# Seven block products in place of eight for the value projection of a perceiver kernel's second pass

**Profiler page.** How to read it: one execution, slowest core, us unless ns; L and a number is a source line. 1 busy time by engine, 2 the same in 40 slices (tenths; PEclk the granted TensorE clock), 3 DMA queues, 4 the chain that set the end, 5 groups by cost and what they waited for, 6 DMA issues and landing times.

```text
span 2872.9 us, 56876 instructions
## 1 busy us (share of the span) xinstructions
PE 2843.7 (99%) x22890; PEld 1377.0 (48%) x22890; DVE 2030.1 (71%) x2470; ACT 1832.1 (64%) x3012; POOL 27.8 (1%) x38
## 2 busy tenths in 40 slices
PE   8999999999999999999999999999999999999999
PEld 4544444444444444454444444444444434455444
DVE  8677777777777777768777777777777777367541
ACT  5676666666666666677666666666666664363640
POOL 0000000000000000000000000000000000000110
PEclk9999999999999999999999999999999999999999
DMA  4200000000000000112000000000000003302630
GB/s 177 102 31 30 29 29 29 29 29 29 29 29 29 29 29 30 45 60 74 30 29 29 29 29 29 29 29 29 29 29 29 30 1 97 103 1 84 239 133 30
DMA packets 29563, 139.19 MB, mean 48 GB/s; under 512 B 3488, under 2 KB 3488, under 8 KB 21280
## 3 DMA queue, kind: packets, MB, share of 16 engines
q1 hardware_dynamic: 29472, 137.92, 13.7%
HBM read 135.81 MB, written 2.10 MB: 48 GB/s over the span
## 4 chain that ended last, share of the span: by engine, by line
PE 98%; DVE 1%; ACT 1%; issue 0%; DMA 0%; ACTq 0%; DVEq 0%
PE ps L1364 62%; PE ps L1425 16%; PE ps L1523 14%; PE ps L1459 1%; PE ps L1393 1%; PE ps L1401 1%; PE ps L729 1%; PE ps L750 1%; PE ps L738 1%; ACT arena L1071 0%; PE ps L1356 0%; PE ps L1437 0%; PE ps L1471 0%; DMA arena<-in_x 0%; DVE ps L1274 0%
## 5 line engine op out<-in xcount | busy, mean ns | idle before, releaser
L1364 PE MATMUL ps<-arena 128*128 128x256 f16 (+1 forms) x11088 | 1820.9, 320 | 1.6 <-ACT arena L520 1.1
L1071 ACT ACTIVATE arena<-ps,arena 128x512 f32<-128x512 f32 x2048 | 1239.4, 689 | 644.2 <-PE ps L1523 633.8
L1364 PEld LDWEIGHTS ps<-arena 128*128 128x128 f16 x11088 | 1046.5, 98 | 836.9 <-issue 262.6
L1333 DVE TENSOR_TENSOR arena<-arena 128x2048 f32<-128x2048 f32 x504 | 1152.4, 2286 | 324.0 <-ACT arena L1071 323.5
L1425 PE MATMUL ps<-arena 128*32 128x512 f32 x4096 | 493.9, 598 | 4.2 <-DVE arena L1277 3.7
L1523 PE MATMUL ps<-arena 32*128 32x512 f16 x6144 | 429.7, 377 | 2.0 <-ACT arena L1071 1.6
L1261 DVE TENSOR_TENSOR arena<-ps,arena 128x512 f32<-128x512 f32 x248 | 171.3, 691 | 126.9 <-PE ps L1425 126.9
L1425 PEld LDWEIGHTS ps<-arena 128*32 128x32 f32 x4096 | 106.6, 109 | 264.5 <-issue 260.1
L1523 PEld LDWEIGHTS ps<-arena 32*128 32x128 f16 x6144 | 116.0, 92 | 234.4 <-issue 94.0
L1123 DVE SCALAR_TENSOR_TENSOR arena<-arena 128x1024 f16<-128x1024 f32 x128 | 155.5, 1217 | 7.2 <-ACT arena L937 7.2
L937 ACT ACTIVATE arena<-arena 128x1024 f16<-128x1024 f32 x128 | 137.7, 1078 | 0.0
(11 more groups left out here) (98 smaller groups left out, 843.4 us busy)
## 6 DMA issues: line engine op xcount, KB each, us to landing
arena<-in_ctx_t SPq DMA_DIRECT2D x64, 1024.0 KB, 4.8
arena<-in_wqkv_t SPq DMA_DIRECT2D x24, 512.0 KB, 4.1
arena<-in_wg_t SPq DMA_DIRECT2D x22, 512.0 KB, 3.5
arena<-in_wu_t SPq DMA_DIRECT2D x22, 512.0 KB, 4.6
arena<-in_wd_t SPq DMA_DIRECT2D x22, 512.0 KB, 4.8
arena<-in_wkv_t SPq DMA_DIRECT2D x16, 512.0 KB, 12.1
arena<-in_wq_t SPq DMA_DIRECT2D x8, 512.0 KB, 10.3
arena<-in_wproj_t SPq DMA_DIRECT2D x8, 512.0 KB, 3.5
```

The source lines that it names most:

```text
L1071: nc.scalar.activation(probs_of(s, u)[:, j], ps[:, SCORES + j, :], ACT.Exp, scale=rs_key[b][:, t, head:head + 1]).then_inc(probs_ready, 1)
L1333: ins = nc.vector.tensor_tensor(acc, acc, p_flat, ALU.add)
L1364: return nc.tensor.matmul(dst, left[a](d), right[b_](d), start=(i == 0), stop=last_item)
```

**Starting point.**

| | before |
|---|---|
| time, median of 3 | 2874.94 us |
| the profiled execution's own time | 2874.72 us |
| its span in the profile | 2872.9 us |
| TensorE (PE) busy | 2843.7 us, 99% |
| VectorE (DVE) busy | 2030.1 us, 71% |
| ScalarE (ACT) busy | 1832.1 us, 64% |
| granted TensorE clock | 1.0 |
| chain that ended last: PE | 98% |
| L1364 MATMUL (the split float16 products) | 1820.9 us, x11088 |
| L1425 MATMUL (exponentials by values) | 493.9 us, x4096 |
| DMA | 139.19 MB, mean 48 GB/s |

**Task.**

```python
# x: 512 x 1024, context: 8192 x 1024, 32 heads of 32
q = x @ Wq.T;  k_raw = context @ Wk.T;  v_raw = context @ Wv.T
q = q.reshape(b, n, 32, 32).transpose(0, 2, 1, 3)
kv = jnp.concatenate([k_raw, v_raw], axis=-1).reshape(b, m, 32, 32, 2)
k = kv[..., 0].transpose(0, 2, 1, 3)
v = kv[..., 1].transpose(0, 2, 1, 3)
q = _rmsnorm(q);  k = _rmsnorm(k)
attn = softmax(einsum('bhnd,bhmd->bhnm', q, k) * 32 ** -0.5)
out = einsum('bhnm,bhmd->bhnd', attn, v)
...
x = x + cross_attention(layernorm(x), context)
x = x + self_attention(layernorm(x));  x = x + ffn(layernorm(x))
```

**Change tried.** In the second pass each chunk's 256 x 1024 by 1024 x 512 value product is cut into two halves along each dimension and computed from seven products of 128 x 512 by 512 x 256 blocks, where eight such blocks made it up. Sums of blocks of the context are made on VectorE in the first pass, in float32, for the chunk three stages ahead, and kept in DRAM; so are the split context chunks. In the second pass the split context is loaded back, and the sums are loaded and split in the place where the context was. The weights' block sums are made in stages 0, 1, 2 and 29. The results of the seven products are combined by four VectorE operations and one ScalarE copy, which replace two ScalarE copies of the values. The seven products stand in step 0 (one), step 1 (three), step 2 (one, behind the exponentials-by-values product) and step 3 (two). The reciprocal roots of the keys' sums move from step 3 to step 4, and the sums go through bank OUTS + 1. The first self-attention weights are split in six other stages, and two of the eight after the cross-attention. The context's scale for the split is 16 where it was 64. In the first pass four stages instead of two stand ahead of the loop.

```diff
+CTX_SCALE = 16.0
+KV_PROD = CTX_SCALE * W_SCALE
...
-        wkv = [pair(32 * p, 32, 2 * KW) for p in range(PASSES)]
+        wkv = [pair(0, 32, 2 * KW), pair(32, 16, KW)]
+        VH = KW // 2
+        PLAIN = {"B11": 0, "B21": 1, "B22": 2}
+        MIXED = {"T1": 0, "T3": 1, "T4": 2, "T2": 3}
+        v_plain = [region(48 + 7 * d, 3, F16).rearrange("p (s o c) -> p s o c", s=2, c=VH) for d in range(DC // 2)]
+        v_mixed = [region(51 + 7 * d, 4, F16).rearrange("p (s o c) -> p s o c", s=2, c=VH) for d in range(DC // 2)]
+        v_raw = region(76, 4).rearrange("p (j k c) -> p j k c", j=2, c=VH)
+        ctx_sums_out = region(212, 8).rearrange("p (k d m) -> p k d m", d=DC // 2, m=P)
+        mixed_hl = [region(at_, 4, F16).rearrange("p (k d m) -> p k d m", d=DC // 2, m=P) for at_ in (76, 166)]
+        product1 = region(170, 1)
...
+        wqkv_of_d = [region(at_, 4, F16).rearrange("p (s c) -> p s c", s=2) for at_ in (16, 20, 24, 120, 124, 28, 32, 36)]
+        wqkv = [None, pair(48, 32, D), pair(166, 32, D)]
+        wproj = pair(16, 32, D)
...
+        K_SLOT, V_SLOT, SA_SLOT = 16, 17, 15
+        wkv_halves = wkv_t.rearrange("(j d p) c -> d p j c", j=2, p=P)
+        for d in range(DC // 2):
+            w_jobs.append((wkv_halves[d][:, :, 1024:1024 + KW], wkv[1][0][:, d::DC // 2], wkv[1][1][:, d::DC // 2], K_SLOT))
...
+        HEAD = 4
+        V_STAGES = (0, 1, 2, NCH - 3)
+        K_STAGES = {(3, 1): 0, (3, 5): 1, (NCH - 4, 1): 2, (NCH - 4, 5): 3}
+        SA_STAGES = {(NCH + 1, 1): 0, (NCH + 2, 1): 1, (NCH + 3, 1): 2, (STAGES - 3, 4): 3, (STAGES - 3, 6): 4,
+                     (STAGES - 2, 1): 5}
...
+        def sums_bank(s, b, p):
+
+            if mixed(s, p):
+                return WORK + 1 - b if isinstance(s, int) and s in (NCH, BACK_STAGE) else OUTS + 1
+            return task_bank(SUMS, b)
...
         def self_attention_and_ffn_act(act, split_w, ln_hi):
+            split_w(W_SA + 6)
+            split_w(W_SA + 7)
...
+            def park(c, b):
+
+                sp.wait_ge(ctx_split, c * 2 + 2)
+                if not isinstance(c, int) or c < NCH:
+                    at_least(sp, ctx_parked, c * 16 - 48)
+                    sp.dma_start(ctx_park[bass.ds(c, 1)].rearrange("c p x -> (c p) x"), region(120 + 8 * b, 8, F16))\
+                        .then_inc(ctx_parked, 16)
+                sp.wait_ge(ctx_sums_made, c * 4 - 8)
+                at_least(sp, ctx_sums_parked, c * 16 - 48)
+                sp.dma_start(sums_park[bass.ds(c % NCH if isinstance(c, int) else c, 1)].rearrange("c p x -> (c p) x"),
+                             region(212, 8)).then_inc(ctx_sums_parked, 16)
...
+            def load_parked(c, chunk, b):
+
+                sp.wait_ge(p3_p4_ready, c - NCH - 1)
+                sp.wait_ge(ctx_parked, 16 * (NCH - 3))
+                at_least(sp, ctx_hl_loaded, c * 16 - 16 * (NCH + 3))
+                sp.dma_start(region(120 + 8 * b, 8, F16), ctx_park[bass.ds(chunk, 1)].rearrange("c p x -> (c p) x"))\
+                    .then_inc(ctx_hl_loaded, 16)
...
+            with sp.Fori(0, (NCH - 8) // 2) as i:
+                for b in range(2):
+                    load_ctx(i * 2 + (8 + b), i * 2 + (8 + b))
+                    park(i * 2 + (7 + b), 1 - b)
...
+            def sums_hi(c, half):
+
+                if not (isinstance(c, int) and c == NCH):
+                    act.wait_ge(ctx_sums_loaded, c * 16 - 16 * NCH)
+                    act.wait_ge(p3_p4_ready, c - NCH)
+                else:
+                    act.wait_ge(ctx_sums_made, 4 * (NCH - 2))
+                at = (slice(None), slice(2 * half, 2 * half + 2))
+                nc.scalar.activation(mixed_hl[0][at], sums_of_ctx(c)[at], ACT.Copy, scale=CTX_SCALE).then_inc(mixed_hi, 1)
...
+            def product1_out(r, b):
+
+                act.wait_ge(p1_ready, r + 1)
+                at_least(act, c11_out, r)
+                nc.scalar.activation(product1, ps[:, WORK + b, 0:VH], ACT.Copy, scale=1.0 / KV_PROD).then_inc(p1_out, 1)
...
-                    if u in (2, 4) and there(s, 1):
+                    if u in (2, 4) and there(s, 1) and not mixed(s, p):
                         at_least(act, pv_done, s * GP)
                         value_copy(s + 1, 1 - b, u // 2 - 1)
...
+                    if u == 0 and mixed(s, p):
+                        product1_out(s + 1 - NCH, b)
...
-                    if u in (4, 6) and there(s, 3):
+                    if u in (4, 6) and p == 0:
                         ctx_hi(s + 3, 1 - b, u // 2 - 2)
+                    if isinstance(s, int) and s == NCH - 2 and u in (0, 2):
+                        sums_hi(NCH, u // 2)
+                    if u in (4, 6) and mixed(s, p) and there(s, 2):
+                        sums_hi(s + 2, u // 2 - 2)
...
+            def ctx_combination(c, k):
+
+                dve.wait_ge(ctx_loaded, (c + 1) * 16)
+                if not isinstance(c, int) or c >= 4:
+                    dve.wait_ge(ctx_sums_parked, c * 16 - 48)
+                if isinstance(c, int) and c == NCH + 1:
+                    dve.wait_ge(mixed_split, 2)
+                out_ = ctx_sums_out
+                if k == 0:
+                    ins = nc.vector.tensor_tensor(out_[:, 0], ctx_block(1, 0), ctx_block(1, 1), ALU.add)
+                elif k == 2:
+                    ins = nc.vector.tensor_tensor(out_[:, 2], ctx_block(0, 0), ctx_block(1, 0), ALU.subtract)
+                elif k == 1:
+                    dve.wait_ge(ctx_sums_made, c * 4 - 11)
+                    ins = nc.vector.tensor_tensor(out_[:, 1], out_[:, 0], ctx_block(0, 0), ALU.subtract)
+                else:
+                    dve.wait_ge(ctx_sums_made, c * 4 - 9)
+                    ins = nc.vector.tensor_tensor(out_[:, 3], ctx_block(0, 1), out_[:, 1], ALU.subtract)
+                ins.then_inc(ctx_sums_made, 1)
...
+            def sums_lo(c, half):
+
+                dve.wait_ge(mixed_hi, c * 2 - 2 * NCH + half + 1)
+                at = (slice(None), slice(2 * half, 2 * half + 2))
+                nc.vector.scalar_tensor_tensor(mixed_hl[1][at], sums_of_ctx(c)[at], CTX_SCALE, mixed_hl[0][at], ALU.mult,
+                                               ALU.subtract).then_inc(mixed_split, 1)
...
+            def v_combinations(d):
+
+                b11, b12, b21, b22 = [v_raw[:, j, k] for j in range(2) for k in range(2)]
+                dve.wait_ge(v_plain_hi, 2 * d + 2)
+                nc.vector.scalar_tensor_tensor(v_plain[d][:, 1, 0], b11, W_SCALE, v_plain[d][:, 0, 0], ALU.mult, ALU.subtract)
+                v_stepped(nc.vector.scalar_tensor_tensor(v_plain[d][:, 1, 1:3], v_raw[:, 1], W_SCALE, v_plain[d][:, 0, 1:3],
+                                                         ALU.mult, ALU.subtract))
+                v_stepped(nc.vector.tensor_tensor(b11, b12, b11, ALU.subtract))
+                v_stepped(nc.vector.tensor_tensor(b12, b22, b12, ALU.subtract))
+                v_stepped(nc.vector.tensor_tensor(b22, b22, b11, ALU.subtract))
+                nc.vector.tensor_tensor(b21, b21, b22, ALU.subtract).then_inc(v_mixed_made, 1)
...
+            def quarters(b):
+
+                return values[1 - b].rearrange("p t (k c) -> p (t k) c", c=VH)
+
+            def work_halves(b):
+                return ps[:, WORK + b, :].rearrange("p (k c) -> p k c", c=VH)
+
+            def c11_and_u2(s, r, b):
+
+                dve.wait_ge(p2_p6_ready, r + 1)
+                dve.wait_ge(p1_out, r + 1)
+                dve.wait_ge(pv_done, s * GP)
+                nc.vector.scalar_tensor_tensor(quarters(b)[:, 0::3], work_halves(1 - b), 1.0 / KV_PROD,
+                                               product1.unsqueeze(1).to_broadcast([P, 2, VH]), ALU.mult,
+                                               ALU.add).then_inc(c11_out, 1)
+
+            def u4_and_u3(r, b):
+
+                dve.wait_ge(p5_p7_ready, r + 1)
+                dve.wait_ge(c11_out, r + 1)
+                nc.vector.scalar_tensor_tensor(quarters(b)[:, 1:3], work_halves(b), 1.0 / KV_PROD,
+                                               quarters(b)[:, 3].unsqueeze(1).to_broadcast([P, 2, VH]), ALU.mult,
+                                               ALU.add).then_inc(u4_u3_out, 1)
+
+            def c22(r, b):
+
+                dve.wait_ge(u4_u3_out, r + 1)
+                nc.vector.scalar_tensor_tensor(quarters(b)[:, 3], work_halves(b)[:, 0], 1.0 / KV_PROD, quarters(b)[:, 2],
+                                               ALU.mult, ALU.add).then_inc(c22_out, 1)
+
+            def c12_and_c21(r, b):
+
+                dve.wait_ge(p3_p4_ready, r + 1)
+                dve.wait_ge(c22_out, r + 1)
+                nc.vector.scalar_tensor_tensor(quarters(b)[:, 1:3], work_halves(1 - b), 1.0 / KV_PROD, quarters(b)[:, 1:3],
+                                               ALU.mult, ALU.add).then_inc(c12_c21_out, 1)
...
+                    if u == 4 and mixed(s, p):
+                        c12_and_c21(s + 1 - NCH, b)
```

(167 more changed lines are left out.)

176 lines of the change are left out of this document (125 added, 51 removed).

**Forecast.** The prediction took TensorE, 98% of the chain that ended last, to bound the kernel: 2874.9 us, less 39.7 for columns, plus 19 for waits and 2 for weight splits and loads, gives 2856 us, range 2840 to 2872.

**Effect.** Change in run time: -0.62%.

The changed kernel takes 2857.09 us (median of four runs, 2856.12 to 2857.89) against 2874.98 us before: a ratio of 0.9938, 95% interval 0.9921 to 0.9955, 17.9 us less. The forecast was 2856 us. The profiled execution took 2856.32 us, its span is 2854.5 us, 18.4 us shorter than the span before.

The account below looks back on a forecast made before the run.

Parts of the forecast that it names:

- Columns: Second-pass value products: 84 matmuls of 256 for 48 of 512, 1.24 us less a stage, 39.7 us in all.
- The wait before the key sums are turned: After step 2's product, TensorE waits about 0.4 us a stage for two VectorE combinations and a copy, some 1.7 us.
- The wait of the keys in step 4: In step 4 the keys wait 0.2 us a stage for VectorE's last combination, which stands behind an addition of exponentials.
- Step 0 fits behind the exponentials: In step 0, 16 exponentials-by-values matmuls (1.9 us) and 12 of 114 ns fit where four exponentials take 2.75 us.
- The first pass costs nothing: First-pass block sums load VectorE by at most 4 x 0.69 us a stage; its 71% leaves room, so no cost.
- Around the seams: Two weight splits after the cross-attention, and later weight loads behind them, cost perhaps 2 us.

**Why the prediction was right, and where its terms were off.**

**The main cause.** The kernel is 17.9 us faster because TensorE, 99% busy before and after, has an eighth fewer columns in the second pass's value products. By start-to-start times that is 10.77 us down to 9.59 us a chunk, 1.18 us, or 37.8 us over 32 chunks. About half of it is given back, because the results have to be combined on VectorE between products: 0.46 us in each second-pass stage (14.7 us), and some 5 us in the stages where the passes or parts of the kernel meet. With an equal number of columns simply left out of the old kernel, and no combination at all, it took 2833.3 us, 41.6 us less than before.

**The total: right to 1 us, by luck in part.** The forecast was 39.7 us taken off, 19 us given back in waits and 2 us where the parts of the kernel meet. Measured are 37.8, 14.7 and about 5 us. The waits came out 4 us smaller, the columns gave 2 us less and the seams cost 3 us more, and these errors cancel.

**Columns: right, slightly high.** The forecast was 39.7 us from 225 ns for 512 columns and 114 ns for 256; the changed kernel shows 37.8. Half-width matmuls keep almost their whole rate: 9.59 us for 84 is 114 ns each. The Trainium skill, on its page "TensorE: Matmul & The Clock Gate" in the section "Back-to-back issue gap", gives, for an isolated matmul, 518 cycles for 512 columns and 262 for 256 at the full clock, 216 and 109 ns. By that, two half-width matmuls cost barely more than one of full width; the trace agrees on this ratio, but both sizes take about 4% longer here (225 and 114 ns), and the measurement decides.

**The wait before the key sums are turned: right in place, 0.31 us where about 0.4 was forecast.** TensorE must turn (transpose) the key sums, and VectorE copies them out only behind its two combinations of the sixth of the seven products, which TensorE makes in step 2. That chain was forecast as two combinations and a copy, 1.7 us with hand-overs; the trace has 1.5 us from the end of the sixth product to the end of the copy. That this chain binds is shown by two runs. With one more operation of 256 columns in it, the wait grew from 0.24 to 0.58 us and the kernel to 2868.3 us. With the sixth product moved ahead of the product of exponentials by values, so that the chain runs under the latter, the wait went and the kernel took 2846.7 us. VectorE's total work is the same or more in both, so its load, 82% between 1400 and 2100 us in the changed kernel, is not what binds.

**The wait of the keys in step 4: wrong.** 0.2 us a stage was forecast, for TensorE's key projections to wait for VectorE's last combination, which stands behind an addition of exponentials. In the changed kernel that combination ends at 1830.96 and the keys start at 1831.22, without a wait. It came up, at about 0.1 us, only in the kernel with the sixth product first. In its place stood a term that the forecast lacked, 0.15 us: the key sums no longer directly follow the product of exponentials by values. Before, the sums started 1.74 us after its start; now the sixth product starts 1.86 us after it and the sums themselves cost 0.03 us more; with the sixth product first they follow directly again, 1.74 us after its start. The failed step and the missing one nearly cancel, so the forecast of 0.6 us for all waits met 0.46 us measured.

**Step 0 fits behind the exponentials: right.** The forecast had the first product and the product of exponentials by values cover the 2.75 us of ScalarE's four exponentials, and no wait for them shows in step 0, which takes 4.03 us. A step has a floor, its scores and the exponentials behind them, which the forecast had not priced. With six of a chunk's 48 value matmuls left out of the old kernel, four of them in steps 1 and 3, which hold no product of exponentials by values, these two steps stopped at 3.36 and 3.49 us, and only 25.5 of about 43 us came through. With all six left out of steps 0 and 2, 41.6 us did. The change puts three of its seven products into step 1 and two into step 3, which makes these steps 4.80 and 4.06 us long, so that none of its columns is lost to the floor.

**The first pass costs nothing: right.** VectorE makes the block sums there and its busy time between 600 and 1000 us rises from 296.6 to 324.2 us, with DMA from 29 to 91 GB/s; a stage stays at 35.95 us. On the page "TensorE: Matmul & The Clock Gate", under "Architectural detail: the array is 16× 32×32, not 1× 128×128", the Trainium skill calls VectorE's queue strictly first in, first out. By that rule an added operation puts off what stands behind it in the queue; the traces agree, as one extra operation of 0.34 us ahead of the copy that TensorE waits for cost 0.32 us a second-pass stage. The block sums of the first pass stand where TensorE waits for nothing behind them, and cost none.

**Around the seams, where the passes and parts of the kernel meet: under-sized.** 2 us was forecast, for two weight splits after the cross-attention. There the gain between the sums of stage 62 and the end is 1.4 us, where the block products of that stage should bring about 2.3, so that term measured 1 us at most. A wait of TensorE of 0.8 us, which the kernel before does not have and whose cause the trace does not name, is most of it. The larger loss was not foreseen: in stage 60 the key sums keep a work bank that the products of step 3 need, and TensorE waits 1.95 us for it and 0.79 us for a combination. With the sums in the other bank the 1.95 us went, and the three stages from 59 to 62 were 2.1 us shorter, of the 3.2 that they had lost. About 1 us more is lost before the sums of stage 33. Of that, 0.72 us is a wait of the same kind (for the key sums' reading) in stage 32, and the rest was not followed up.

**What to carry to other kernels.**

A block scheme with seven products for eight pays an eighth of the columns at once, and then loses what its combinations put between products on an in-order engine: price the chain from the end of the product to the next thing that TensorE needs from it, and set it against the TensorE work in that gap. Move the product that starts the longest chain ahead of work that does not depend on it; here that was worth 10.4 us more. Before columns are taken out, check each step for its own floor: a step that is already as long as the other engine's work that the next step needs gives nothing.

**What the runs showed of the hardware.**

With the sixth product first, a TensorE wait of 0.58 us and one of 1.95 us, whose ends lie 2.4 us apart, were followed by a stretch of 4 us with a mean granted clock of 0.62, of which 3 us stood at 0.50, and 24 matmuls of 256 columns took 4.45 us there. In the changed kernel waits of 0.95, 0.25 and 1.95 us, the first ending 5 us before the second, left the clock at 1.00 and the same matmuls at 2.78 us. Why the one fell and the other did not was not tried.
